# Unread matmuls ahead of fourteen waiting TensorE units in the first two and last two batches

**Profile.** The page is one execution under the profiler, slowest core; times in us unless marked ns, Lnnn a source line. Parts: engine busy times, 40 slices in busy tenths (PEclk is TensorE's granted clock), DMA queues, the critical chain, the costliest instruction groups (busy, mean ns, idle before and its releaser), DMA issues.

```text
span 1691.9 us, 26736 instructions
## 1 busy us (share of the span) xinstructions
PE 1567.8 (93%) x10774; PEld 1061.7 (63%) x10790; DVE 1413.6 (84%) x1807; ACT 874.8 (52%) x846; POOL 227.2 (13%) x154
## 2 busy tenths in 40 slices
PE   7587899999999999999999999999999999988865
PEld 6363757576675757576675757576675757554534
DVE  6787997988889897988889897988889897987746
ACT  2214365564736465564736455564736465564523
POOL 2331400111020110111020111111020111110000
PEclk9798899999999999999999999999999999998978
DMA  6343405023050505032050505023050505022000
GB/s 218 126 46 113 60 9 78 1 56 31 17 69 14 72 14 72 2 58 28 17 70 14 72 2 80 6 53 33 15 71 14 72 3 83 1 42 30 1 13 13
DMA packets 100128, 75.81 MB, mean 45 GB/s; under 512 B 6045, under 2 KB 85149, under 8 KB 99497
## 3 DMA queue, kind: packets, MB, share of 16 engines
q1 hardware_dynamic: 100008, 74.10, 25.2%
HBM read 52.58 MB, written 20.97 MB: 43 GB/s over the span
## 4 chain that ended last, share of the span: by engine, by line
PE 58%; DVE 16%; ACT 9%; DMA 7%; issue 5%; SPq 3%; POOL 1%; POOLq 0%; ACTq 0%; DVEq 0%
PE psum L826 9%; PE psum L888 7%; PE psum L977 7%; PE psum L950 7%; DMA attn_mem<-q_dram 6%; PE psum L846 6%; PE psum L867 6%; PE psum L901 6%; PE psum L969 4%; ACT ffn_mem L1117 2%; ACT L1117 2%; DVE ffn_mem L1403 2%; SPq L717 2%; PE psum L930 2%; ACT ffn_mem L1139 2%
## 5 line engine op out<-in xcount | busy, mean ns | idle before, releaser
L1311 DVE TENSOR_REDUCE mneg<-psum 128x4 f32<-128x1024 f32 x256 | 302.0, 1216 | 41.9 <-PE psum L867 39.1
L1029 ACT ACTIVATE attn_mem<-psum 128x1024 f32<-128x1024 f32 x256 | 251.8, 1025 | 119.1 <-PE psum L901 106.5
L1026 ACT ACTIVATE ffn_mem<-psum 128x1024 f32<-128x1024 f32 x160 | 161.0, 1027 | 192.5 <-PE psum L922 94.7
L867 PE MATMUL psum<-kst,attn_mem 96*128 96x256 bf16 x1024 | 140.6, 277 | 21.4 <-DMA attn_mem<-q_dram 13.1
L901 PE MATMUL psum<-attn_mem,kst 98*128 98x512 bf16 x512 | 139.6, 384 | 16.8 <-ACT ffn_mem L1117 6.6
L1403 DVE TENSOR_TENSOR ffn_mem<-ffn_mem 128x1024 f32<-128x1024 f32 x128 | 150.7, 1219 | 0.6
L1029 ACT ACTIVATE work<-psum,neg_one 128x1024 f32<-128x1024 f32 x32 | 35.7, 1115 | 206.0 <-PE psum L826 206.0
L888 PE MATMUL psum<-attn_mem,vpad 128*32 128x256 f32 x2048 | 136.1, 389 | 2.0 <-ACT attn_mem L1029 1.7
L867 PEld LDWEIGHTS psum<-kst,attn_mem 96*128 96x128 bf16 x1024 | 96.0, 98 | 63.0 <-DMA attn_mem<-q_dram 19.1
L977 PEld LDWEIGHTS psum<-had,ffn_mem 128*128 128x128 f32 x1024 | 122.9, 192 | 13.7 <-issue 7.6
L995 PE MATMUL psum<-downT,qdT 128*128 128x512 fp8e4 x512 | 118.7, 386 | 10.2 <-ACT qdT L1026 10.2
(11 more groups left out here) (147 smaller groups left out, 2609.2 us busy)
## 6 DMA issues: line engine op xcount, KB each, us to landing
attn_mem<-q_dram SPq DMA_DIRECT2D x192, 128.0 KB, 7.7
q_dram<-work SPq DMA_DIRECT2D x48, 256.0 KB, 2.6
x_in<-in_x SPq DMA_DIRECT2D x16, 512.0 KB, 3.8
out<-r SPq DMA_DIRECT2D x32, 256.0 KB, 3.4
ffn_mem<-in_L_ffn_w_gate SPq DMA_DIRECT2D x1, 4096.0 KB, 22.1
ffn_mem<-in_L_ffn_w_up SPq DMA_DIRECT2D x1, 4096.0 KB, 14.3
ffn_mem<-in_L_ffn_w_down SPq DMA_DIRECT2D x1, 4096.0 KB, 14.0
c_in<-in_ctx SPq DMA_DIRECT2D x16, 128.0 KB, 2.3
```

Source lines behind the costliest of these rows:

```text
L867: last = mm(region(f"max{u}", n)[:, i * T:(i + 1) * T], qst[0:KR, GQ * g + i, t * P:(t + 1) * P], kst[0:KR, g, :], start=True, stop=True)
L1026: return nc.scalar.activation(dst, src, ACT.Copy)
L1029: return nc.scalar.activation(dst, src, ACT.Exp, **kw)
L1311: nc.vector.tensor_reduce(mneg[:, h, t, GQ * g:GQ * (g + 1)], region(f"max{u}", n).rearrange("p (h t) -> p h t", h=GQ), AX_X, ALU.max, neg ...
```

**Old kernel.**

| what | value |
|---|---|
| time, median of 3 | 1690.74 us |
| profiled execution, its own time | 1693.74 us |
| span of its trace | 1691.9 us |
| mean granted clock of TensorE | 0.967 |
| PE busy | 1567.8 us (93%) |
| DVE / ACT / POOL busy | 1413.6 (84%) / 874.8 (52%) / 227.2 (13%) us |
| chain that ended last, shares | PE 58%, DVE 16%, ACT 9%, DMA 7%, issue 5% |

**Reference program.**

```python
def layer(x, ctx):
    q, k, v = x @ Wq.T + bq, x @ Wk.T + bk, x @ Wv.T + bv
    kv = cumsum((elu(k) + 1) * v, axis=1)
    x = layernorm(x + ((elu(q) + 1) * kv * 32 ** -0.5) @ Wo.T + bo)
    # cross attention: 32 query heads and 8 key/value heads of 16, keys = values = ctx
    x = layernorm(x + softmax(q_heads(x) @ k_heads(ctx).T / 4) @ v_heads(ctx))
    # h_bitlinear: Walsh-Hadamard transform, 8-bit quantized rows, ternary weights
    return layernorm(x + h_bitlinear(silu(h_bitlinear(x, w_gate)) * h_bitlinear(x, w_up), w_down))
```

**Change tried.** A table gives for fourteen (unit, batch) pairs a number of matmuls. `fill_begins` issues them once the unit's bank is free. They multiply the Hadamard matrix by the identity (128x128, f32) into the first 128 columns of the unit's own bank, which the unit then overwrites, and signal nobody. In three places (`features`, `s_max`, `s_scores`) `fill_begins` moves ahead of the wait for operands; in the other units it stays where it was.

```diff
--- before.py
+++ after.py
@@ -542,6 +542,11 @@
                     fills_in[b] += 1
                     place[unit_of(name, args), n] = (b, fills_in[b])
         filled = [sem(f"filled{b}") for b in range(8)]
+        idle_fill = {
+            ("xT", 0): 5, ("quarter00", 0): 9, ("O", 0): 9, ("y1T", 0): 16, ("xT", 1): 12, ("max7", 0): 4,
+            ("out1", 0): 7, ("scores15", 15): 6, ("dn1", 14): 7, ("hT", 15): 19, ("qxT", 15): 17,
+            ("dT0a", 15): 28, ("dn0", 15): 10, ("dn1", 15): 7,
+        }
         reader = {}
         owner = {}
 
@@ -560,6 +565,8 @@
                     batch, v = owner[bank]
                     after(pe, reader[v][0], batch, reader[v][1])
                 owner[bank] = (n, u)
+            for _ in range(idle_fill.get((u, n), 0)):
+                nc.tensor.matmul(region(u, n)[:, 0:P], ident[:, :], had[:, :], start=True, stop=True)
 
         def fill_ends(mm, u, n):
             mm.then_inc(filled[place[u, n][0]], 1)
@@ -817,9 +824,9 @@
                 def features(self, n, u, w, j, e):
 
                     if e == 0:
+                        fill_begins(pe, u, n)
                         after(pe, xT_made, n)
                         pe.wait_ge(bias_set, BIASES)
-                        fill_begins(pe, u, n)
                     o = region(u, n)[:, e * L:(e + 1) * L]
                     mm(o, brow[:, e * P:(e + 1) * P], bsel[:, j, :], start=True, stop=False)
                     for c in range(DC):
@@ -859,10 +866,10 @@
                 def s_max(self, n, u):
 
                     h, t, g = u // 8, u // 4 % 2, 4 * (u // 8) + u % 4
+                    fill_begins(pe, f"max{u}", n)
                     if u % 8 == 0:
                         after(pe, q_stacked[h], n)
                         after(pe, kst_made[h], n)
-                    fill_begins(pe, f"max{u}", n)
                     for i in range(GQ):
                         last = mm(region(f"max{u}", n)[:, i * T:(i + 1) * T], qst[0:KR, GQ * g + i, t * P:(t + 1) * P],
                                   kst[0:KR, g, :], start=True, stop=True)
@@ -892,11 +899,11 @@
 
                 def s_scores(self, n, u):
 
-                    if u % 8 == 0:
-                        after(pe, m_stacked[u // 8], n)
                     g, t = divmod(u, TT)
                     v = f"scores{u}"
                     fill_begins(pe, v, n)
+                    if u % 8 == 0:
+                        after(pe, m_stacked[u // 8], n)
                     for h in range(0, GQ, 2):
                         last = mm(region(v, n)[:, h * L:(h + 2) * L], kst[0:KM, g, t * P:(t + 1) * P],
                                   qst[0:KM, GQ * g + h:GQ * g + h + 2, :], start=True, stop=True)
```

**Estimate beforehand.** The middle runs at the full clock, so only both ends, where TensorE waits and then runs at its lower clock, could change: 1690.7 - 6.5 (fillers) + 3.5 (28 misplaced fillers) = 1687.7 us, range 1681 to 1693.5 us.

**Outcome.** The edit cost 0.54% of the run time.

The changed kernel takes 1700.53 us (median of 6 runs, 1700.31 to 1702.52) against 1690.95 us for the kernel before in the same comparison: 1.0054 times as long, 95% interval 1.004 to 1.0068, or some 9.1 us more. The profiled execution took 1700.60 us with a span of 1698.7 us.

What follows compares the result with a forecast made beforehand.

Steps and rivals of the forecast that it cites:

- one group of fillers that comes behind its wait: Last batch's first token tile transposes: 28 fillers behind the butterfly wait, 11.1 us against 7.6 us, adding 3.5 us.
- The gain of the fillers: Waits at both kernel ends: fillers win 40 to 45 per cent of 15 us lost to the lower clock, 6.5 us.
- the down projection dn0 of batch 15 among the gains: Last batch, behind a 3.21 us wait: 4.93 us instead of about 3.6 us, 1.3 us too long.
- let these fillers end after 2.2 us and lose the clock in part: 17 or 19 fillers end after about 2.2 us, leaving some 3 to 4 us idle, enough to lose the clock.
- The price of a filler: Any filler at the full clock: 0.12 us, from thirty-two Hadamard matmuls in 4.08 us.
- That the transposes would run at the upper clock behind the fillers: Last batch's first tile: sixteen matmuls run cold in 3.7 us, then sixty at 0.12 us take 7.4 us.
- Only dT0a has its fillers behind the wait: One unit, the last batch's first token tile transposes, waits before its fill begins; its 28 fillers add 3.5 us.
- The moved waits: Three kinds of units: the prediction does not mention them and its sum has no term for them.
- strongest way to the slow side: Early fillers save no clock while the 28 misplaced ones cost 3.5 to 6 us: 1695 us; slower by over 0.3%, chance 0.07.

**Why the prediction was wrong.**

Forecast were 1687.7 us and a range of 1681 to 1693.5 us: a gain of 6.5 us, as unread matmuls (fillers) inside TensorE's waits keep its clock up, less 3.5 us for one group of fillers that comes behind its wait. Measured were 1700.53 us, 0.54% or 9.1 us more than the kernel before.

**The main cause: six of the fourteen units get their fillers behind the long wait, not inside it, and the work that waited then waits for the fillers too.** The fillers are issued by the function that first waits for the unit's PSUM bank. For the transposes of the last batch's first token tile (the unit dT0a) the wait for their operand, the butterfly on VectorE, stood ahead of that function. For the other five (max7 of batch 0, scores15, dn0 and dn1 of batch 15, dn1 of batch 14) the bank wait is itself the long wait. The bank of the down projections (dn) was last used by the transposed quantized rows, and what frees it is the very copy that makes the projection's operand. Fillers there lengthen the chain. Without these six units' fillers the kernel took 1688.94 us, 11.6 us less; with nothing but these six units' fillers it took 1707.00 us, 11.4 us more than with no filler at all (1695.59 us).

Four kernels, all of them with the moved waits of the change (the bank wait ahead of the operand wait in three kinds of units), make a square, and the parts add up. The ratios are each against the kernel before as it ran beside them, and so are fairer than differences of medians:

| ratio to the kernel before | other eight units without fillers | other eight units with fillers |
|---|---|---|
| six units without fillers | 1.0014 | 0.9978 |
| six units with fillers | 1.0089 | 1.0054 |

The six cost 0.75 and 0.76% (12.7 and 12.9 us of 1691), the eight gain 0.36 and 0.35% (6 us), the moved waits cost 0.14% (2.4 us): 2.4 - 6.0 + 12.8 = 9.2 us, the measured 9.1 us. Of the eight, seven fill a wait. The first input transposes (xT of batch 0) get their five fillers behind 1.41 us of idle time and start 1.3 us later, but the next work that waits for VectorE starts only 0.16 us later.

**Step by step:**

- *The gain of the fillers, forecast at 6.5 us: right in size (6 us), by luck.* The forecast counted the down projection dn0 of batch 15 among the gains, with 1.3 us; its stage grew by 3.9 us. In the first batch the output projection took 3.60 instead of 6.38 us, in the last one the gate/up matmuls 1.90 instead of 3.60 us. But the forecast let these fillers end after 2.2 us and lose the clock in part; in fact 17 of them (qxT, batch 15) ran for 4.06 us, and the clock held in the stretch from 1620 to 1640 us (1.00 instead of 0.67). Other fillers gave less, or overran: those same 17, started at the lower clock, took 6.30 us in two other kernels and held the unit behind them back by 2 us.
- *The price of a filler, taken at 0.12 us: wrong by a factor of two.* The forecast read the trace's 32 Hadamard matmuls in 4.08 us as 32 calls. They are sixteen; an f32 matmul that is not a transpose is issued as two instructions of 0.12 us. So the 28 fillers of dT0a were 56 instructions and ran 8.35 us, and the stage grew from 7.55 to 14.31 us, by 6.8 us and not by 3.5 us. (The sum of the 3.5 us also has a slip: sixty matmuls at 0.12 us are 7.2 us and not 7.4 us.) That the transposes would run at the upper clock behind the fillers was right: 1.91 instead of 3.67 us. Leaving these 28 out brought the kernel from 1700.53 to 1695.04 us; issuing them ahead of the wait, with nothing left out, brought it to 1694.41 us.
- *Only dT0a has its fillers behind the wait: wrong, and the larger miss.* The forecast saw dT0a because its wait stands in the source ahead of the fill, and took every wait inside the fill for a short one. The two last down projections grew from 4.93 to 8.83 us and from 3.61 to 6.96 us, and scores15 cost 1.4 us. With dT0a's fillers kept and those of the five units left out, the last part of the kernel (from the last norm of batch 13 on) shrank by 8.7 us, 183.5 to 174.8 us, and the whole by 3.4 us. The difference had been lost ahead of it: 1.7 us before the first of the five units is reached, and 3.5 us around a wait for a load in mid-kernel, at about 575 us.
- *The moved waits (the bank wait ahead of the operand wait in three kinds of units), put at nothing: a miss of 2.4 us.* Alone, with no filler anywhere, they gave 1.0014 (1.0004 to 1.0025). In all seven kernels that have them a steady batch took 95.03 to 95.08 us instead of 94.92 us, some 2 us in all, at the cross attention's wait for the load of q. Why the order of two waits costs this is not shown.

The forecast's own strongest way to the slow side, 1695 us, was another one: no clock saved, and 3.5 to 6 us for the 28 fillers of dT0a. The clock was saved, and the misplaced fillers of six units cost 12.8 us.

Not every filler behind a wait loses by its full length. In batch 14 seven fillers at 1602.54 us took 1.66 us and the down projection behind them 3.62 instead of 5.30 us: even. But what followed differed: a Hadamard product of batch 15, some 14 us later, took 3.39 to 3.75 us in the three kernels that have these fillers and those of the unit after them (hT), and 2.02 us in the two that have only the latter.

The fillers of max7 (batch 0; eight instructions, 0.96 us) may have paid. Of the six units only this one comes ahead of the last part of the kernel, so that what the kernels differ in before it is due to these fillers or to chance. The granted clock from 120 to 140 us was 0.91 in all four kernels that have them and 0.59, 0.60, 0.66 and 0.83 in the four that don't. From the first norm of batch 0 to that of batch 1, kernels with them took 0.3, 2.2 and 2.7 us less than the same kernels without the six or the five units. By the start of the last part the gap was 5.5, 3.4 and 4.8 us, but in the first two of these most of it is one long load wait in mid-kernel, and the first norm, ahead of max7, already differed by 1.7 us either way. So the six cost 16.0 and 14.8 us in the last part but 12.8 us in all. No run leaves out max7 alone, so its gain is argued and not shown.

What decides is the time that the unit needs: dn1 of batch 15 ran at the upper clock without fillers (3.61 us) in every kernel that had none, so there was nothing to win.

**What to carry to other kernels.**

Before work is put "into a wait", ask which semaphore ends that wait, and where in the instruction stream it is waited for. A wait for a free buffer can be the same event as the wait for the operand; the filler has to go into a buffer that is already free, ahead of both, or it becomes part of the chain. Price a filler by the instruction count in the trace and not by the calls in the source, and at the lower clock, since that is when it runs longest and can overrun. Count what the unit behind it loses today: a unit that already runs at the upper clock can't pay for a filler. And price a swap of two waits by a run of its own; here it was taken as free and cost some 2 us.

**What the runs showed of the hardware.**

- A filler with f32 operands of 128x128 took 0.23 to 0.24 us at the upper level: two instructions, 38 of them in 4.40 us. Eight more bf16 transposes of the same 128 columns took 0.45 us (16 in 1.06 us, 8 in 0.61 us), 0.056 us each. The Trainium skill, page "FP8 and Floating Point Precision", section "TensorE Precision Notes", says of true FP32 that it takes four passes through the array; by that rule, the trace agrees: 0.23 / 0.056 is 4.1.
- The same wait and the same work were followed by different times. The down projection behind a 3.21 us wait took 4.93 and 4.92 us in the two kernels without fillers in the last batch, and 6.33 and 6.39 us in two with fillers further ahead, since the clock came back later. Of the same kernel, too, the mean granted clock differed from run to run: 0.979 to 0.985 over the ten runs of the one with dT0a's fill ahead of its wait, which took 1691.03 to 1698.8 us. The Trainium skill, page "TensorE: Matmul & The Clock Gate", section "Part 1: The HAM clock gate (the "warmup" mystery)", says that the same kernel has a different count of slow matmuls at its start from run to run. The different mean clocks fit that; no run here counts those matmuls.
- Work without a gap did not always bring the clock back sooner. In the changed kernel 20 filler instructions from 1674.47 us on ran 4.43 us with a granted clock of 0.50, and the projection behind them still took 4.40 us instead of 3.6 us. In the kernel before, the projection alone had the upper clock back early enough to end after 4.93 us.
- Thirty-four filler instructions took 4.06 us in one kernel (granted clock 1.00) and 6.30 us in another (0.61 over 7 us). A count that fits a wait at one level overruns it at the other.
- A wait for a load of 1.97 us instead of 0.26 us, in the middle of the kernel, went with 3.3 us more for that batch; the granted clock of the 20 us around it was 0.91. In the kernel before, a wait of 1.93 us for the same kind of load at 766 us left the clock at 1.00, and its batch took 96.63 us, 1.7 us over the usual 94.92 us. The middle of such a kernel is not as safe from the clock as its mean of 1.00 suggests.
